# Spare TensorE products in three waits of the first attention

## The diff under test

It makes 13 more spare products ahead of the first turn (19 in place of 6), and adds 4 ahead of the first step of the own keys and 5 between their two steps, before the waits for the second half of the context and of the queries.

```diff
-WARM_START = 6
+WARM_START, WARM_KEYS = 19, [4, 5]
...
-            def own_products(dst, weights, moving, steps, ready=()):
+            def own_products(dst, weights, moving, steps, ready=(), spares=0):
                 for k in range(steps):
                     if k:
+                        stay_busy(spares)
                         for signal in ready:
                             pe.wait_ge(*signal)
...
-            def own_keys(bank, ready=()):
+            def own_keys(bank, ready=(), spares=0):
                 return own_products(lambda rows: ps[rows, bank, 0:P], lambda k, c: qd[:, k, c],
-                                    lambda k, b: ct[:, k, keys(b)], K, ready)
+                                    lambda k, b: ct[:, k, keys(b)], K, ready, spares)
...
+                stay_busy(WARM_KEYS[0])
                 pe.wait_ge(ld_ct[0], 16)
                 pe.wait_ge(qd_ready[0], 1)
-                own_keys(3, ready=[(ld_ct[1], 16), (qd_ready[1], 1)]).then_inc(sc_ps, 1)
+                own_keys(3, ready=[(ld_ct[1], 16), (qd_ready[1], 1)], spares=WARM_KEYS[1]).then_inc(sc_ps, 1)
```

## The program it belongs to

```python
qkv = x @ W_qkv.T                      # x: layer norm of (8, 128, 256)
Q = qkv[..., :D]
coef = (alpha * beta_q + (1.0 - alpha) * beta_k) * scale * tau
scores = coef * jnp.einsum('bsd,bnd->bsn', Q, K_mem)      # K_mem = V_mem = ctx (8, 128, 256)
scores = scores - jnp.max(scores, axis=-1, keepdims=True)
thr = jax.lax.top_k(scores, clip_k)[0][..., -1:]          # clip_k = 54
scores = jnp.where(scores < thr, -jnp.inf, scores)
att = jax.nn.softmax(scores, axis=-1)
return jnp.einsum('bsn,bnd->bsd', att, V_mem) @ W_o.T
```

## The kernel as it stood

| | before |
|---|---|
| median of 3 runs | 159.77 us (159.19 to 161.32) |
| the profiled execution's own time | 158.73 us |
| its span, slowest core (core 7) | 156.9 us |
| spans of cores 0 to 7 | 156.1, 155.9, 155.4, 155.8, 156.8, 155.8, 155.6, 156.9 us |
| mean granted clock of cores 0 to 7 | 1.000, 0.999, 1.000, 1.000, 0.989, 1.000, 1.000, 0.989 |
| TensorE busy on core 7 | 147.7 us, 94% of the span |
| chain that ended last, by engine | PE 85%, DMA 5%, DVE 4%, ACT 2% |

### Profiler output for the unedited kernel

How to read it: one execution, slowest core, us unless ns; L and a number is a source line. 1 busy time by engine, 2 the same in 40 slices (tenths; PEclk the granted TensorE clock), 3 DMA queues, 4 the chain that set the end, 5 groups by cost and what they waited for, 6 DMA issues and landing times.

```text
span 156.9 us, 2934 instructions; the slowest of 8 cores (155.4 to 156.9 us)
## 1 busy us (share of the span) xinstructions
PE 147.7 (94%) x1061; PEld 118.8 (76%) x1061; DVE 107.1 (68%) x288; ACT 87.2 (56%) x159; POOL 33.4 (21%) x35
## 2 busy tenths in 40 slices
PE   7649999999999999999999999999999998999993
PEld 6524467587887988889967887888889966688992
DVE  1519955885779958829957799799538946764641
ACT  3006344459997976299695393964378511262630
POOL 2600304120139981000010100000000001315910
PEclk9986999999999999999999999999999999999999
DMA  5999999999998600049991039999999663000000
GB/s 106 227 285 291 323 277 241 321 343 336 309 299 278 259 4 0 6 132 330 255 319 71 0 113 313 294 278 343 324 352 379 211 157 122 4 0 0 0 0 33
DMA packets 9715, 31.13 MB, mean 198 GB/s; under 512 B 1499, under 2 KB 3558, under 8 KB 8166
## 3 DMA queue, kind: packets, MB, share of 16 engines
q1 hardware_dynamic: 9558, 30.96, 62.8%
q10 hardware_dynamic: 144, 0.00, 0.0%
HBM read 30.82 MB, written 0.13 MB: 197 GB/s over the span
## 4 chain that ended last, share of the span: by engine, by line
PE 85%; DMA 5%; DVE 4%; ACT 2%; issue 1%; SPq 1%; DVEq 0%
PE ps L705 24%; PE ps L736 16%; PE ps L625 8%; PE ps L576 6%; PE ps L715 5%; DMA ct<-ctx_t 5%; PE ps L588 4%; PE ps L824 3%; PE ps L841 3%; PE ps L730 2%; PE ps L797 2%; PE ps L560 1%; PE ps L639 1%; ACT down_high L959 1%; PE ps L607 1%
## 5 line engine op out<-in xcount | busy, mean ns | idle before, releaser
L959 ACT ACTIVATE high_ring<-up_ring 128x1024 fp32r<-128x1024 f32 (+3 forms) x30 | 27.8, 975 | 6.4 <-DMA up_ring<-w_in 6.4
L736 PE MATMUL ps<-down_ring,ht 128*128 128x256 f32 (+2 forms) x116 | 27.8, 380 | 0.0
L1360 DVE TENSOR_TENSOR low_ring<-up_ring,high_ring 128x1024 fp32r<-128x1024 f32 (+2 forms) x24 | 26.1, 1127 | 0.0
L705 PE MATMUL ps<-high_ring,xt_h 128*128 128x512 f32 (+3 forms) x60 | 23.9, 400 | 0.1
L506 POOL TENSOR_TENSOR rstd<-var_eps,mhalf 128x1 f32<-128x1 f32 x8 | 4.7, 590 | 89.4 <-DVE var_eps L1213 79.9
L736 PEld LDWEIGHTS ps<-down_ring,ht 128*128 128x128 f32 (+2 forms) x116 | 20.7, 190 | 2.5 <-issue 0.3
L705 PE MATMUL ps<-low_ring,xt_h 128*128 128x512 f32 (+3 forms) x60 | 22.2, 372 | 0.0
L1057 ACT ACTIVATE s_act<-ps,rstd 128x512 f32<-128x512 f32 (+5 forms) x18 | 10.8, 602 | 14.1 <-PE ps L705 11.0
L705 PE MATMUL ps<-high_ring,xt_l 128*128 128x512 f32 (+3 forms) x60 | 17.4, 372 | 0.0
L524 POOL TENSOR_TENSOR low_ring<-up_ring,high_ring 128x1024 fp32r<-128x1024 f32 (+1 forms) x6 | 12.6, 2139 | 3.7 <-issue 3.7
L625 PE MATMUL ps<-kv_w,ct 128*128 128x512 f32 (+1 forms) x32 | 12.7, 536 | 0.0
(11 more groups left out here) (226 smaller groups left out, 252.2 us busy)
## 6 DMA issues: line engine op xcount, KB each, us to landing
up_ring<-w_in SPq DMA_DIRECT2D x11, 1024.0 KB, 9.9
down_ring<-w_in SPq DMA_DIRECT2D x12, 512.0 KB, 10.8
down_ring<-w_in SPq DMA_DIRECT2D x4, 384.0 KB, 10.8
up_ring<-w_in SPq DMA_DIRECT2D x2, 768.0 KB, 12.9
ct<-ctx_t SPq DMA_DIRECT2D x2, 512.0 KB, 7.4
cn<-ctx_n SPq DMA_DIRECT2D x1, 1024.0 KB, 13.2
up_ring<-w_in SPq DMA_DIRECT2D x2, 512.0 KB, 15.9
rest_w<-rest_in SPq DMA_DIRECT2D x1, 1024.0 KB, 18.8
```

The lines of the kernel that those rows point to most:

```text
L705: last = pe.matmul(dst, src[:, k, :], half(g, a, a + group.width), start=p == 0, stop=p == len(parts) - 1)
L736: last = pe.matmul(ps[:, Y_BANK, 0:D], ht[0:size, g % 2, a:a + P], down_ring[0:size, slot, c * D:(c + 1) * D], start=first and c == 0, sto ...
L959: return act.activation(dst, src, ACT.Copy)
L1360: last = dve.tensor_tensor(low_halves(g, a, b), weights(g, a, b), highs(g, a, b).bitcast(F32), ALU.subtract)
```

## Forecast, written ahead of the run

TensorE was taken to bound nearly the whole kernel. First turn at 7.0 to 7.7 us, about 5.4 to the own keys' end and 5.7 of products put the weights at 17.8 to 18.7; predicted 159.2 us, 157.8 to 160.6.

## On the chip

The edit cost 0.81% of the run time.

The kernel with the change took 160.45 us (median of 7 runs, 160.25 to 161.06) against 159.77 (7 runs, 158.79 to 161.32): a ratio of 1.0081, 95% interval 1.0052 to 1.0111. The ratio leaves out executions that took over 1.5% more than the fastest of their kernel, so it stands above the quotient of the two medians (1.0043). The kernel with the change is slower, by under one per cent.

What follows compares the result with a forecast made beforehand.

Steps and rivals of the forecast that it cites:

- the clock is won back: Products of keys and values: filling the waits keeps the clock and gives back 1.1 us on cores 4 and 7.
- the start of the first turn: Ahead of the first attention: about eight of 19 spares slow, eleven fast, so the turn starts at about 7.0 to 7.7 us.
- the gain itself: Whole kernel: a small gain in the median, within 2% (chance 0.92), as every core should keep its clock.
- the way from the turn to the own keys: TensorE's queue: turn 0.3, spares 1.1, queries 1.0, spares 0.9, step 0.5, spares 1.1, step 0.5; 5.4 us in all.
- The last step: Own keys to turn of the weights: 5.7 us of products, so weights turned at about 17.8 to 18.7 us.
- levelling the cores is free: Undisturbed cores lose 1.4 to 2 us, only reaching the slowest; core 7 stays within half a microsecond.
- The rival that was named: Ahead of the first turn: all 19 spares run at 0.49 us, turn at 10.3, time about 162.7; slower by over 2%: 0.04.

## Afterwards

### Why the prediction was wrong

**The outcome and its cause.** The change cost 0.81% (0.52 to 1.11). The main cause is that spare products stood in TensorE's in-order queue after the waits they were to fill had ended, or where there was no wait at all. On the slowest core spares hold 10.77 of the chain's first 14.1 us, 11 old ones and 22 added. Most of the loss is the nine at the own keys (the scores of each token with the keys of its own sequence): alone, with six spares in front as before, they made the kernel slower by 0.71% (0.35 to 1.07), while the 13 in front alone cost 0.22% (-0.07 to 0.51), which is not told from nothing. With these 13 alone seven of the eight cores ran both steps of the own keys without a wait: the later start had used up nearly all of the waits for the context that the nine were to fill (core 3 kept 0.46 and 0.67 us).

**Right: the clock is won back, and its size on core 7.** The prediction had the wait for the context cost core 7 its clock and 1.1 us of products. With the change the granted clock is 1.00 on all cores, the twelve products take 5.70 us in place of 6.79, and the way from the own keys to the turn of the weights (the transposition of the attention weights that follows them) is 0.89 us shorter. Where the nine spares alone met a core with the wait to fill, that core turned its weights 1.24 us earlier than core 7 of the kernel before. But the prediction read the loss of clock from one execution, as a matter of cores 4 and 7. In twenty executions of the kernel before on one chip the cores with the loss change, and the time goes with it: 157.98 to 158.25 us in the three where no core's mean clock fell below 0.998, 158.87 to 160.20 in the eleven with a lowest mean of 0.989, 160.49 to 160.90 in the six with 0.978 or 0.979. Their median is 159.3, so keeping the clock everywhere at no price would have won about 1.2 us (an estimate from these times); the spares cost more than that.

**Wrong: the start of the first turn** (the transposition of the normed tokens, the first product that the result needs). The prediction let the rate of the 19 spares in front of it double near 4.9 us, "about eight of the 19 run slowly and eleven fast", and set the turn at 7.0 to 7.7 us. It took that moment from core 7 of one execution and used it for all cores. After, it came near 4 us on core 6 and between 7 and 8 on core 7, and the turn started at 6.75 to 7.14 us on five cores, as forecast or earlier, and at 8.08, 8.21 and 8.34 on the other three. Those three have the three longest spans, 158.5 to 158.7, and the slowest core is the time. On each of the eight cores the span is the start of this turn plus 150.3 to 150.5 us, so a later start is lost in full. With the nine at the own keys alone, the gap in front of the turn does not decide the moment: core 5, idle 1.21 us there, was at the full rate behind it, and core 3, idle 0.63, was not. The Trainium skill, on TensorE: Matmul & The Clock Gate (What's actually happening), says that the moment is not tied to the start of the kernel, and that one kernel shows different counts of slow products from run to run. The trace shows such a difference from core to core: of the 19 spares about seven were slow on core 6 and about 15 on core 7, worked out from 5.69 and 7.28 us between the first spare and the turn, at 0.43 us for a slow and 0.22 for a fast one (five took 2.13 us on a slow core and 1.12 on a fast one, from their start to that of the queries).

**Without a term: the gain itself.** A turn at 7.7 us, the end of the forecast, would by the same 150.4 us still give a span of about 158.1 (an estimate), 1.2 above the slowest of before. The prediction's own sum held no gain either: it put the turn of the weights on core 7 at 17.8 to 18.7 us, about where it had been (18.11), so nothing in that sum paid for the small gain that was forecast.

**Mis-sized: the way from the turn to the own keys.** It was given as 5.4 us and "a little less"; on core 7 it took 5.8 (8.34 to 14.13). The five spares between the two steps took 1.31 us in the chain and had been put at 1.1; the two steps took 1.19 together and had been put at 1.0. With the later turn that sums to own keys at 14.13 us, against the 12.1 to 13.0 forecast, and the weights at 19.80, against 17.8 to 18.7. The last step, 5.7 us from the keys to the weights, came out (5.67), in part by luck: the prediction had the products of keys and values set it, but the chain runs through VectorE's sort (the search for the 54th largest score of each row), which happened to take as long as the products (they end at 19.72 us, the sort at 19.76).

**Wrong: that levelling the cores is free.** The prediction saw that undisturbed cores would lose 1.4 to 2 us and took this for no more than bringing them level with the slowest. Cores 1, 2, 5 and 6 lost 1.4 to 2.2, but cores 0 and 3 went from 156.1 and 155.8 to 158.6 and 158.5, and even the fastest core, at 157.2, is now above the slowest of before (156.9). The place to look was the pair of waits of 1.86 and 1.04 us on core 7. On core 2 of the same trace the two steps ran as one row without a wait, so nine spares could only add their 2.2 us there (TensorE's rows on core 2 before: the queries, then the own keys):

```profile
7.74 1.90 PE L651 MATMUL ps<-xt,attn_w 128*128 128x128 f32 x8
9.57 1.19 PE L588 MATMUL ps<-ct,qd 128*32 128x128 f32 x32
```

**The rival that was named,** all 19 spares at the slow rate and 162.7 us, did not come: no core ran all of them slowly, and the time is 160.45. But its mechanism is what happened in part.

### What to carry to other kernels

In this kernel a spare product cost nothing only while the wait that it filled outlasted it. The cores had different waits, some none, and the core on which the spares did not fit set the time; so price a fill from the core with the shortest wait. Count spares in time at the slower of the two rates seen, as the moment of the change of rate differed from core to core in one execution. When two fills lie in one queue, price the second with the waits that the first one leaves. Ask first whether an earlier fill holds the clock already: here 19 in front did so without any at the own keys (1.00 from 8 to 16 us on all eight cores of the profiled execution).

### What the runs showed of the hardware

The moment at which TensorE's rate doubled differed by some 3 us between cores that ran the same unbroken stream of products (near 4 us on core 6, between 7 and 8 on core 7). Through the early half rate the granted clock read 1.00, while a spare took 0.43 us in place of 0.22; the later fall in the kernel before did show in that column, as 0.50 (1.2 GHz) from 12 to 14 us. Ahead of that fall, on core 7, lay two waits of 1.86 and 1.04 us with 0.65 us of products between them, and no longer one.
